# The four potential weights alone on ScalarE's queue, VectorE's new order in the expert stage, and constant matmuls ahead of it

**Trace summary.** One profiled execution on the slowest core, in us unless ns is written; L12 is line 12 of the kernel. 1 busy time (PEld: TensorE's weight loads), 2 busy tenths in 40 slices (PEclk: granted clock), 3 DMA queues, 4 the chain that ended last, 5 costly groups with the idle time before them and its releaser, 6 DMA issues.

```text
span 828.6 us, 20527 instructions
## 1 busy us (share of the span) xinstructions
PE 687.0 (83%) x6337; PEld 517.5 (62%) x6337; DVE 547.1 (66%) x1787; ACT 408.5 (49%) x866; POOL 344.7 (42%) x492
## 2 busy tenths in 40 slices
PE   5868988998987987988988888898891899999930
PEld 5845654754763763764764674574580899989930
DVE  4296757667668668667676676766766466656636
ACT  0001173474374474465555446447442477767725
POOL 4433164264165066057047136235324254444435
PEclk9999998998999999899899899899896799999975
DMA  8400000000000000000000000000023222222144
GB/s 303 152 18 15 1 21 21 2 20 20 0 20 20 0 20 20 0 10 26 3 0 32 7 0 23 16 0 20 20 101 80 66 70 67 70 62 69 53 139 186
DMA packets 30621, 36.67 MB, mean 44 GB/s; under 512 B 9674, under 2 KB 22859, under 8 KB 30320
## 3 DMA queue, kind: packets, MB, share of 16 engines
q1 hardware_dynamic: 21678, 22.95, 9.0%
q0 software_dynamic: 4608, 9.59, 3.4%
q10 hardware_dynamic: 4290, 3.59, 1.3%
HBM read 23.35 MB, written 12.76 MB: 44 GB/s over the span
## 4 chain that ended last, share of the span: by engine, by line
PE 50%; DVE 20%; issue 14%; POOL 5%; ACT 4%; DMA 3%; DVEq 2%; SPq 1%; ACTq 1%; POOLq 0%
PE bank L1493 9%; PE bank L1780 7%; PE bank L1790 6%; PE bank L1658 4%; PE bank L1529 3%; PE bank L1627 3%; POOL rstd L727 3%; PE bank L1645 3%; ACT mix L535 3%; DVE stats L1019 3%; PE bank L1577 2%; PE bank L1585 2%; PE bank L1666 2%; PE bank L1418 2%; PE bank L1679 1%
## 5 line engine op out<-in xcount | busy, mean ns | idle before, releaser
L724 POOL TENSOR_SCALAR vare<-mv 128x1 f32<-128x1 f32 (+1 forms) x113 | 25.2, 223 | 263.5 <-DVE mv L1024 263.2
L641 ACT ACTIVATE hT<-bank,qT 128x128 f32<-128x128 f32 x288 | 82.1, 368 | 53.4 <-PE bank L1780 53.4
L831 POOL DMA_INDIRECT expert_out<-xa,v_sb x72 | 71.0, 986 | 87.9 <-DVE xa L1351 62.0
L1143 DVE TENSOR_REDUCE negmax<-bank 128x4 f32<-128x512 f32 x128 | 79.5, 682 | 19.7 <-PE bank L1627 19.7
L1780 PE MATMUL bank<-xnT,qT 128*128 128x128 f32 x576 | 82.2, 287 | 2.6 <-DVE qT L1337 1.8
L769 POOL DMA_INDIRECT expert_in<-xb_rows,slot_u x72 | 71.7, 996 | 22.9 <-issue 18.5
L535 ACT ACTIVATE mix<-bank 128x512 f32<-128x512 f32 x128 | 66.1, 603 | 30.5 <-PE bank L1645 30.5
L1790 PE MATMUL bank<-w_t,hT 128*128 x576 | 77.1, 277 | 0.5 <-DVE xa L1344 0.5
L1780 PEld LDWEIGHTS bank<-xnT,qT 128*128 128x128 f32 x576 | 71.6, 195 | 7.9 <-DVE qT L1337 2.6
L727 POOL TENSOR_TENSOR rstd<-vare,minus_half 128x1 f32<-128x1 f32 (+1 forms) x113 | 69.6, 616 | 10.0 <-POOL vare L724 1.4
L1493 PE MATMUL bank<-xqT,w_qkv 128*128 128x512 f32 x144 | 72.0, 608 | 0.7 <-ACT xqT L535 0.7
(11 more groups left out here) (299 smaller groups left out, 1507.7 us busy)
## 6 DMA issues: line engine op xcount, KB each, us to landing
v_sb<-expert_in SPq DMA_DIRECT2D x72, 66.0 KB
ctxT<-in_ctxT SPq DMA_DIRECT2D x9, 256.0 KB, 2.9
w_t<-in_w_t ACTq DMA_DIRECT2D x1, 2064.0 KB, 7.4
x_all<-in_x SPq DMA_DIRECT2D x4, 512.0 KB, 7.8
xT_all<-in_xT SPq DMA_DIRECT2D x4, 512.0 KB, 8.6
w_t<-in_w_t SPq DMA_DIRECT2D x1, 2048.0 KB, 7.4
x_all<-expert_out SPq DMA_DIRECT2D x4, 512.0 KB, 10.2
mix<-expert_out SPq DMA_DIRECT2D x3, 512.0 KB, 7.8
```

The lines of the kernel that those rows point to most:

```text
L641: ins = nc.scalar.activation(hx[j % 2][:, c, :], bank[2 + j % 2][:, c * P:(c + 1) * P], ACT.Gelu, bias=w1c[j % 2][:, FF + c:FF + c + 1])
L831: nc.gpsimd.indirect_dma_start(ys[:, :], bass.IndirectOffsetOnAxis(ap=tag[j % ROWS][:, HOME - P:HOME - P + 1].bitcast(U32), axis=0), ysb[j ...
L1143: nc.vector.tensor_reduce(negmax[t % 2][:, i, 28:28 + XC], b[:, :].rearrange("p (c n) -> p c n", c=XC), AX.X, ALU.max, negate=True).then_i ...
```

**Timings so far.**

| what | value |
|---|---|
| median of 3 runs (lowest, highest) | 828.18 us (825.29, 830.7) |
| the profiled execution: its own time | 830.45 us |
| its span, first to last instruction | 828.6 us |
| PE busy, DVE busy, ACT busy, POOL busy | 687.0, 547.1, 408.5, 344.7 us |
| mean granted TensorE clock (1 is 2.4 GHz) | 0.935 |
| chain that ended last: PE, DVE, issue, POOL, ACT, DMA | 50%, 20%, 14%, 5%, 4%, 3% |

**Computes.**

```
xn1   = layernorm(x); pot = xn1 @ w_pot + b_pot              # 2 numbers per token
V, gamma = pot[..., 0], softplus(pot[..., 1]) + 0.1
bk    = diagonal of the inverse of a tridiagonal matrix       # two continued fractions along the 128 tokens
x1    = x + bk @ w_bk + b_bk
heb   = decayed linear attention of layernorm(x1), 8 heads of 64, decay from gamma
x2    = x1 + heb @ w_out + b_out
x     = layernorm(x + x2 + gelu_tanh(layernorm(x2) @ w_ff1 + b) @ w_ff2 + b)
x     = layernorm(x + cross_attention(x, ctx_1024, mask), 16 heads of 8)
x     = layernorm(x + experts(x))   # 8 experts, 2 per token, hidden width 512, exact gelu
```

**Patch.**

- ACT issues only w_pot, ln1_g, ln1_b, b_pot (POT_LOADS), on a semaphore `pot_loaded` of their own; DVE and PE wait for that. ident, antid, fold_id go to SP, behind x and ahead of LOADS; PE waits for them ahead of the turn into `d_row`.
- `potentials` has `fill(1)` in place of `fill(2)`.
- Ahead of the loop `first_norm(1)` stands behind `decayed(None, 1)`; ACT runs one gelu (tanh form) on a constant behind `heb_copy`.
- At the border PE runs 56 matmuls on constants: 6, then 11 behind each pair of scatters that POOL has issued, then 6 when SP has seen all rows landed. SP reads the row numbers of the first four tiles ahead of the first wait. `hidden(0)` waits for the first turned tile, not for two.
- In the expert stage DVE runs `weighed` one tile later, behind the next tile's `weights`, and reads expert numbers one tile further ahead.

```diff
+        POT_LOADS = [ (w_pot, ...), (ln1_g, ...), (ln1_b, ...), (b_pot, ...) ]
         PRE_LOADS = [ (ident, ...), (antid, ...), (fold_id, ...) ]
...
+            for dst, src in PRE_LOADS:
+                sp.dma_start(dst, src).then_inc(pre_loaded, 16)
             for dst, src in LOADS:
...
-            dve.wait_ge(pre_loaded, 16 * len(PRE_LOADS))
+            dve.wait_ge(pot_loaded, 16 * len(POT_LOADS))
...
             def potentials(q):
-                fill(2)
+                fill(1)
...
-            drained(dve, None, "xh2T")
-            first_norm(1)
             for t in range(T):
                 decayed(None, t)
+                if t == 1:
+                    drained(dve, None, "xh2T")
+                    first_norm(1)
...
+            early = [row_of(j) for j in range(4)]
             for j in range(TILES):
-                row_in(j)
+                row_in(j, early[j] if j < 4 else row_of(j))
...
+            spin(bank[7], 6)
+            for n in range(T):
+                pe.wait_ge(rows_issued, n + 1)
+                spin(bank[7], 11)
+            pe.wait_ge(rows_landed, 1)
+            spin(bank[7], 6)
             pe.wait_ge(table_ready, 1)
...
             for j in range(TILES):
                 if j + 2 < TILES:
                     turned_rows(j + 2)
-                    experts.append(expert_of(j + 2))
                     weights(j + 2, experts[j + 2])
+                if j > 0:
+                    weighed(j - 1)
+                if j + 3 < TILES:
+                    experts.append(expert_of(j + 3))
                 results(j, experts[j])
-                weighed(j)
+            weighed(TILES - 1)
```

More of the change, by code:

```diff
@@ L298, in bass_decoder @@
         pre_loaded = sem("pre_loaded")
+        pot_loaded = sem("pot_loaded")
         xT_loaded = [sem(f"xT_loaded{q}") for q in range(4)]
@@ L325, in bass_decoder @@
         w2_loaded = sem("w2_loaded")
+        rows_issued, rows_landed = sem("rows_issued"), sem("rows_landed")
         x1b_ready, xf_ready, xsum_ready, xab_ready = (
             sem("x1b_ready"), sem("xf_ready"), sem("xsum_ready"), sem("xab_ready"))
-        high_ready, low_ready = sem("high_ready"), sem("low_ready")
-        negmax_ready = sem("negmax_ready")
+        high_ready = sem("high_ready")
         rsum_ready = sem("rsum_ready")
@@ L351, in bass_decoder @@
         stored = [sem(f"stored{n}") for n in range(2)]
[L353 to L354 removed]
+        dve_held, pool_held, sp_held = sem("dve_held"), sem("pool_held"), sem("sp_held")
         own_ready, y_drained = sem("own_ready"), sem("y_drained")
@@ L404, in bass_decoder @@
         block = ctx.enter_context(nc.Block())
+        POT_LOADS = [
+            (w_pot[:, :], A["w_pot"]), (ln1_g[:, :], A["ln1_g"]), (ln1_b[:, :], A["ln1_b"]),
+            (b_pot[:, :], A["b_pot"]),
+        ]
         PRE_LOADS = [
-            (w_pot[:, :], A["w_pot"]), (b_pot[:, :], A["b_pot"]),
-            (ln1_g[:, :], A["ln1_g"]), (ln1_b[:, :], A["ln1_b"]), (ident[:, :], A["ident"]),
-            (antid[:, :], A["antid"]), (fold_id[:, :], A["fold_id"]),
+            (ident[:, :], A["ident"]), (antid[:, :], A["antid"]), (fold_id[:, :], A["fold_id"]),
         ]
@@ L475, in _, with row_of, row_in @@
             sp.dma_start(w2_t[:, :, :, :], A["w2_t"]).then_inc(w2_loaded, 16)
-            def row_in(j):
-                row = sp.value_load(tab[0:1, 1, j:j + 1], min_val=0, max_val=EXP * REGION - P)
+            def row_of(j):
+                return sp.value_load(tab[0:1, 1, j:j + 1], min_val=0, max_val=EXP * REGION - P)
+            def row_in(j, row):
                 if j == 0:
@@ L481, in row_in @@
                     sp.wait_ge(scattered, 16 * (SEQS + T) * TOPK)
+                    sp.sem_inc(rows_landed, 1)
                 if j >= ROWS:
@@ L515, in _ @@
         def _(act):
-            for dst, src in PRE_LOADS:
-                act.dma_start(dst, src).then_inc(pre_loaded, 16)
+            for dst, src in POT_LOADS:
+                act.dma_start(dst, src).then_inc(pot_loaded, 16)
             act.wait_ge(z_ready, 1)
@@ L578, in _ @@
                 heb_copy(None, t)
+            nc.scalar.activation(act_warm[:, :], minus_half[:, 0:1], ACT.Gelu_apprx_tanh)
             keys_high(None)
@@ L775, in rows_out @@
                     row_out(t)
+                    pool.sem_inc(rows_issued, 1)
             first_sum_in(0)
@@ L1356, in _ @@
             dve.wait_ge(experts_loaded, 16 * len(EXPERT_LOADS))
-            experts = [expert_of(0), expert_of(1)]
+            experts = [expert_of(0), expert_of(1), expert_of(2)]
             weights(0, experts[0])
@@ L1423, in _ @@
             fill(10)
-            pe.wait_ge(pre_loaded, 16 * len(PRE_LOADS))
+            pe.wait_ge(pot_loaded, 16 * len(POT_LOADS))
+            pe.wait_ge(ones_ready, 2)
             pe.wait_ge(wpotg_ready, 1)
@@ L1432, in _ @@
                 potentials(q)
+            pe.wait_ge(pre_loaded, 16 * len(PRE_LOADS))
             pe.wait_ge(zlink, 4)
@@ L1796, in _ @@
             turn_rows(1)
+            pe.wait_ge(turned_copied, 2 + 1)
+            hidden(0)
             pe.wait_ge(turned_copied, 2 + 2)
-            hidden(0)
             for j in range(TILES):
```

**Outcome.** Run time went down by 1.6%.

The changed kernel took **814.27 us** (median of 10 runs, 810.16 to 818.89), the kernel before, on the same chip, 829.16 (10 runs, 824.15 to 830.72): a ratio of 0.9836, 95% interval 0.9807 to 0.9865, or 14.9 us by the medians. A second job gave 815.55 us and 0.9818 (0.9753 to 0.9884).

The account below looks back on a forecast made before the run. Took the chain of waits as the bound, PE being 83% busy. Start 3.8, ahead of the loop 1.1, border 3.7 and expert stage 6.4 sum to 15.0 us off the median 828.18, giving 813 us, range 807 to 822.

Parts of the forecast that it names:

- the loads: Start: the four small loads on their own semaphore finish near 9.2 us, so w_potg starts 4.8 us earlier.
- the expert stage: Tiles 1 to 69: with DVE's new order PE sets a 1.90 us interval, 131.1 us for 137.45, 6.4 us gained.
- the scan's loss: Start: POOL's folds now run under the earlier scan and cost it 3.1 us, leaving 3.8 us gained.
- the step ahead of the loop: Before the loop: group 1's normalisation moves into DVE's next wait for PE, 1.1 us gained.
- the border: Between loop and expert stage: earlier hidden(0) 1.2 us, clock kept up by constant matmuls 2.5 us, together 3.7 us gained.
- (a): Rival, start: POOL's folds block the scan whole, gain 1.9 us in place of 3.8, time 815; chance 0.15.
- (d): Rival, start: the four loads still land near 14 us, gain 1.6 us, time 815.2; chance 0.04.
- The range: Whole kernel: the forecast time's ends, 807 to 822 us, from the added bounds of the parts.
- The fills: Start: each of four quarters loses one fill of 0.53 us, 2.1 us saved.
- again from 642: Border: constant matmuls keep PE busy from 631 to 641 us, and the last six resume from 642.
- the clock's return: Border: read from the earlier trace as full clock some 5.5 us after the matmuls resume.
- The loop keeps its length: Loop, from 108 to 625 us: not edited, so no gain or loss there.

Follow-up runs that it names:

- start_alone: Kernel before with only the four small weights on their own queue, the other three loads on SP, and one fill for two: 827.04 us, ratio 0.9954.
- norm_first: Changed kernel with group 1's normalisation back ahead of the decayed loop: 814.14 us, one run.
- fed_two_reads: fed_base plus twelve more constant matmuls ahead of the wait for landed rows, and two row numbers read early in place of four: 805.86 us, ratio 0.9664.
- after_again: Changed kernel profiled once more, unchanged: loop 517.76 us with eight half-clock stretches, border 27.19 us.
- no_spins: Changed kernel without the 56 constant matmuls at the border and their waits: 817.36 us, ratio 0.9849.
- fed_no_border: fed_base without the 56 constant matmuls at the border and their waits: 808.21 us, ratio 0.9675.
- fed_base: fed_on_act unchanged, run on another chip as base for further runs: 808.2 us, ratio 0.9684.
- loop_fed: Changed kernel with constant matmuls, five and two, ahead of two PE pauses in each loop pass: 799.47 us, ratio 0.9648.
- fed_on_act: Changed kernel with both the edits of loop_fed and of weights_on_act: 795.76 us, ratio 0.9612.
- weights_on_act: Changed kernel with the scaling of w_qkv and w_ff1 on ACT in place of POOL: 811.39 us, ratio 0.9777.

**Why the prediction came out, and which steps missed.**

The time, 814.3 for 813 forecast, is near, in part by luck: the loads and the expert stage held, the scan's loss held in size but not in place, the step ahead of the loop missed by half, the border failed, and the loop's chance was left out. By time alone rivals (a) and (d), both at 815, can't be told from the forecast; the rows decide. The folds cost 0.9 us and not (a)'s 5.0, and the four loads let w_potg start at 8.95 us and not at (d)'s 14. The range held, but its end at 822 counts gains of at least 1.2 us for the border and 3 for the stage, where the prediction itself had given 0 as the lower end of both.

- **Loads and fills held.** w_potg at 8.95 (9.2 forecast), d_row at 30.63 (30.5). The fills saved 1.7 us in place of 2.1: one alone took 0.63 us and not 0.53. The clock is not why: it was at half there in after (0.50) and full in start_alone (1.00), where a fill took 0.64.
- **What the later scan costs: the size held, the place did not.** The forecast was 3.1 us for the folds. From d_row to neg_id the scan grew by 2.6 us, from 29.89 to 32.52, but the folds make 0.9 of it; the C copies lost 4.0 us under w_qkv, a step I had not priced because it cost nothing before, and Cs and the fifteen Sp steps, less disturbed than before, gave back 1.2 and 1.1. I had weighed only one rule of the Trainium skill, SBUF — State Buffer, section "Who interferes with whom", the one on two SBUF inputs. The trace agrees with it poorly: Ya, Yb, Yc and Y read SBUF twice and lose 0.9 us in all under some 5 us of folds. The same section of the Trainium skill says that `copy` and `tensor_scalar` can contend for the pair of ports shared with GpSimd as well, when their operands meet the conditions of a two-port mode, and that the one that loses blocks for the whole of the other's instruction. The trace agrees: one of the eight C copies took 4.05 us under w_qkv's 4.20.
- **Ahead of the loop, 1.1 us forecast, 0.47 measured.** The step that missed: I took DVE's 1.11 us of normalising as all of PE's wait. Without it DVE waits for PE's scores, so the rest is PE's own chain (norm_first).
- **The border, 3.7 us forecast, is the step that failed**: 2.90 and 0.50 us in after's two profiles. Over the six profiles of the table with the whole new border it took 25.8 us in the mean, beside 27.7 in the three with the old one: some 1.9 us. The earlier hidden(0) is there: from the first row load's issue to it 2.5 to 2.7 us in place of 3.73. But the first row load comes later after the loop, 17.84 and 19.36 us against 17.25. One cause shows: the reads on SP hold both it and the signal for the last six matmuls, by some 0.3 us (fed_two_reads). The other lies ahead of them: SP issues the last padding DMA 15.0 to 15.6 us after the loop in those six profiles, 14.8 to 14.9 in the three, and in after_again that issue alone took 1.46 us in place of 0.33; why stays open. The sentence that PE would be busy to 641 and "again from 642" failed too: the fifty were done 15.0 us after the loop, where 641 means 16.1, and the pause was 2.7 to 4.2 us. Where it was 2.71 the clock stayed up; where it was 4.21 it fell, and hidden(0) to the outputs of tile 1 took 5.10 us in place of 4.42 (6.71 before). The prediction also read the clock's return from the earlier trace rows too short: it came 7.8 us after PE resumed, not 5.5. The constant matmuls by themselves moved no time that these runs can tell (no_spins, fed_no_border).
- **The expert stage held**: 131.05 us for 131.1, with one stall near the same tile, and the same alone on before. In after_again the stall was smaller, 130.11.
- **"The loop keeps its length" was true of the kernel, not of a run.** The 7.6 us that the first profile of after gained there are three half-clock stretches that did not come. after_again, with all eight, has a span of 817.0, 11.6 below before's 828.6. So the edits' part is 11.6 to 14.5 us (22.1 less 7.6), and how much of the medians' 14.9 us is stretches that fell out in the timed runs stays open, since these have no trace.

**What to carry to other kernels.**

Before moving work of one engine under another's chain, price every step of the chain that will lie there, the ones that cost nothing now too. A signal that keeps PE busy should be given ahead of any other work of the engine that gives it (here worth some 0.3 us), and a stretch of constant matmuls has to reach to the real ones. Look for places inside a loop where PE pauses and the clock may fall: on one chip seven constant matmuls a pass gained as much as this whole change.

**What the runs showed of the hardware.**

- The half-clock stretch in an otherwise busy loop is partly chance: with the same work and the same pauses of 1.4 and 0.7 us, five to eight of eight passes had one, at 1.7 to 2.5 us for one of 6.8 us, and on the first chip this makes up much of the spread between runs of one kernel. At the start of the program, too, kernels with the same instructions there differed: from 16 to 24 us the granted clock was 0.50 in after and after_again and 1.00 in no_spins. The Trainium skill, TensorE: Matmul & The Clock Gate, Part 1, says of this first stretch of matmuls that the number which run at the low clock varies from run to run of one kernel; these three profiles agree.
- Filling the two pauses ended the stretches on one chip; on another, two to six came back in fed_base and the three others, with `negmax` of the second tile starting up to 2.85 us after DVE went idle in place of 1.24. On the first chip that wait was 2.0 us in three passes of loop_fed and two of fed_on_act, the longer ones (62.8 to 63.2 us), and in no pass of after was it over 1.31: so the longer wait came with the constant matmuls in the loop. What it waits for there, and whether the chip or the moment makes the difference, was not tried.
- What POOL does beside it matters to DVE's instructions with two operands in SBUF: under some 5 us of POOL's scalings and casts sixteen of them lost 0.9 us in all, but under xbk and cumg, which read two tensors themselves, Ya and Yb took 1.28 and 1.11 us in place of 0.27, each to the end of POOL's instruction (weights_on_act). Cs, which lost 2.25 us under POOL's scaling of w_qkv in before, fits neither.
